# Scores and probabilities of a token-local attention laid out head, part, key head; and expert tiles of two kinds taken in turn

**Profile.** The page is one execution under the profiler, slowest core; times in us unless marked ns, Lnnn a source line. Parts: engine busy times, 40 slices in busy tenths (PEclk is TensorE's granted clock), DMA queues, the critical chain, the costliest instruction groups (busy, mean ns, idle before and its releaser), DMA issues.

```text
span 1383.7 us, 16644 instructions
## 1 busy us (share of the span) xinstructions
PE 1087.8 (79%) x5478; PEld 705.5 (51%) x5478; DVE 834.4 (60%) x1706; ACT 567.7 (41%) x983; POOL 460.9 (33%) x378
## 2 busy tenths in 40 slices
PE   3999979999999959998677976407999677797630
PEld 2466765455555335666655755303455354675520
DVE  5667645566665356766685663336978938465422
ACT  2366632455554435665436653202111124564310
POOL 1255300000000004554436550164756404654035
PEclk9999986999998569999978997757989757998775
DMA  4022200000000201222104542210111111444212
GB/s 119 1 82 72 99 1 1 2 3 2 1 1 2 62 1 31 78 75 68 32 2 132 70 94 85 72 50 0 15 8 14 16 39 26 119 70 91 101 58 70
DMA packets 97721, 64.51 MB, mean 47 GB/s; under 512 B 39888, under 2 KB 82046, under 8 KB 97662
## 3 DMA queue, kind: packets, MB, share of 16 engines
q1 hardware_dynamic: 91774, 51.70, 12.5%
q0 software_dynamic: 5888, 12.07, 5.5%
HBM read 36.74 MB, written 12.06 MB: 35 GB/s over the span
## 4 chain that ended last, share of the span: by engine, by line
PE 52%; DVE 20%; issue 10%; ACT 8%; POOL 4%; DMA 3%; SPq 2%; another core or an unknown queue 1%; DVEq 0%; POOLq 0%
PE banks L1996 9%; PE banks L1865 5%; DVE normed L1151 5%; ACT hid_high L833 4%; PE banks L1563 4%; PE banks L1564 4%; PE banks L1565 4%; PE banks L1902 4%; POOL y_rows L725 4%; PE banks L1830 3%; PE banks L1854 2%; PE banks L1604 2%; DMA spare_dl<-d_low 2%; PE banks L1765 2%; PE banks L1680 2%
## 5 line engine op out<-in xcount | busy, mean ns | idle before, releaser
L1250 DVE TENSOR_TENSOR hid_low<-hid_full,hid_high 128x512 fp32r<-128x512 f32 x136 | 94.3, 694 | 136.5 <-ACT hid_high L875 119.5
L1363 DVE TENSOR_REDUCE mx<-banks 128x1 f32<-128x384 f32 (+3 forms) x256 | 117.8, 488 | 88.2 <-PE banks L1865 87.7
L713 POOL DMA_INDIRECT x_rows<-xn_d,idx_u x120 | 126.2, 1051 | 113.4 <-PE banks L1777 46.6
L933 ACT ACTIVATE wide<-banks 128x1024 f32<-128x1024 f32 (+3 forms) x128 | 90.0, 704 | 123.3 <-PE banks L1890 123.0
L1154 DVE TENSOR_TENSOR hid_low<-normed,hid_high 120x512 fp32r<-120x512 f32 x96 | 92.0, 958 | 67.0 <-ACT hid_high L833 67.0
L1996 PE MATMUL banks<-wide,consts 128*128 128x256 f32 x256 | 121.2, 642 | 7.4 <-issue 5.7
L725 POOL DMA_INDIRECT y_rows<-y_d,pos_u x64 | 60.9, 951 | 146.5 <-DMA y_d<-y_turned 127.6
L873 ACT ACTIVATE hid_full<-banks,be1c 128x512 f32<-128x512 f32 x96 | 66.8, 696 | 80.8 <-PE banks L1565 62.9
L833 ACT ACTIVATE hid_high<-normed 120x512 fp32r<-120x512 f32 x96 | 60.7, 632 | 87.4 <-DVE normed L1151 87.2
L1865 PE MATMUL banks<-aarena 32*128 32x384 f32 (+3 forms) x256 | 93.5, 405 | 0.0
L1996 PEld LDWEIGHTS banks<-wide,consts 128*128 128x128 f32 x256 | 58.2, 229 | 65.5 <-issue 55.5
(11 more groups left out here) (278 smaller groups left out, 2642.4 us busy)
## 6 DMA issues: line engine op xcount, KB each, us to landing
warena<-in_L_ffn_w_kernel SPq DMA_DIRECT2D x32, 344.0 KB, 3.3
y_d<-y_turned SPq DMA_DIRECT2D x30, 256.0 KB
warena<-in_L_ffn_wo_kernel SPq DMA_DIRECT2D x16, 300.0 KB
spare_uh<-u_high SPq DMA_DIRECT2D x14, 256.0 KB
spare_ul<-u_low SPq DMA_DIRECT2D x14, 256.0 KB
spare_dh<-d_high SPq DMA_DIRECT2D x14, 256.0 KB
spare_dl<-d_low SPq DMA_DIRECT2D x14, 256.0 KB
u<-in_L_ffn_We SPq DMA_DIRECT2D x1, 2048.0 KB
```

Source lines behind the costliest of these rows:

```text
L713: pool.indirect_dma_start(x_t[:, v % 3, k, :], None, xn_d[:, :], bass.IndirectOffsetOnAxis(ap=idx_u[:, 4 * v + k:4 * v + k + 1], axis=0))\
L1363: ins = dve.tensor_reduce(mx[:, j % 2, qt, r:r + 1], B[g % 2][:, at:at + P * (qt + 1)], AX, ALU.max)
```

**Timings so far.**

| what | value |
|---|---|
| median of 3 runs | 1382.06 us (1378.89 to 1384.43) |
| the profiled execution, its own time | 1385.52 us |
| its span, first to last instruction | 1383.7 us |
| PE, DVE, ACT, POOL busy | 79%, 60%, 41%, 33% of the span |
| mean granted clock of PE | 0.854 of 2.4 GHz |

**Task.**

```python
def _L1_attn_ref(x, Wq, Wk, Wv, Wo, bo):
    N_HEADS = 16
    N, S, D = x.shape
    H = N_HEADS
    hd = D // H
    q = (x @ Wq.T).reshape(N, S, H, hd).transpose(0, 2, 1, 3)
    k = (x @ Wk.T).reshape(N, S, H, hd).transpose(0, 2, 1, 3)
    v = (x @ Wv.T).reshape(N, S, H, hd).transpose(0, 2, 1, 3)
    att = jnp.einsum('nqhd,nkhd->nhqk', q, k)
    att = jax.nn.softmax(att / jnp.sqrt(jnp.asarray(hd, x.dtype)), axis=3)
    out = jnp.einsum('nhqk,nkhd->nqhd', att, v).reshape(N, S, D)
    return out @ Wo.T + bo

def _L1_ffn_ref(x, Wr1, br1, Wr2, br2, Ws1, bs1, Ws2, bs2, We1, be1, We2, be2):
    I = 512
    E = 8
    K = 2
    ...
    gates = jax.nn.softmax(logits, axis=-1)
    tg, ti = jax.lax.top_k(gates, K)
    tg = jax.nn.softmax(tg / K, axis=-1)
    out = jax.nn.silu(xf @ Ws1 + bs1) @ Ws2 + bs2
    for e in range(E):
        h = jax.nn.silu(xf @ We1[e] + be1[e]) @ We2[e] + be2[e]
        w = jnp.sum(tg * (ti == e), axis=-1)
        out = out + w[:, None] * h
```

**Change tried.** Two things are changed, apart from each other.

In `mixing` the products lie as [query head, part, key head]. ACT copies k and v with one instruction, both turned so that the head is innermost (`kvT_t`), and copies of q only the 4 heads that POOL needs (`q_t`). DVE reads its 12 query heads from the PSUM bank itself, so the bank may be written again only when DVE has made its products: `queries` gains a wait for `made`. PE's 8 matmuls over the part read runs of 16 adjacent numbers. The buffer `pvs` moves from SBUF to two PSUM banks.

In `mixture1` the tiles alternate: v = 0, 2, 4, ... 14 are static, v = 1, 3, ... 13 are spare (`TILE_ORDER`), so that `FIRST_SPARE` is 5. In SP's program copy i of spare weights now stands ahead of the `y_rows` of the same tile.

```diff
--- before.py
+++ after.py
@@ -72,7 +72,22 @@
 SLOTS1 = 512
 TABLE = (STATIC + SPARE) * SLOTS1 // P
 UNITS1 = BLOCKS + STATIC + SPARE
-FIRST_SPARE = BLOCKS + STATIC
+
+TILE_ORDER = [n // 2 + STATIC * (n % 2) for n in range(STATIC + SPARE)]
+FIRST_SPARE = BLOCKS + TILE_ORDER.index(STATIC)
+
+
+def spare_of(w):
+
+    v = TILE_ORDER[w - BLOCKS] if w >= BLOCKS else 0
+    return v - STATIC if v >= STATIC else None
+
+
+def static_of(w):
+
+    return E if w < BLOCKS else TILE_ORDER[w - BLOCKS]
+
+
 PAIRS1 = TOP * TILES
 POOL_UNITS = 2
 SPARE_RING = 3
@@ -352,12 +367,11 @@
         o_all = ei_f[:, 0:TOK].rearrange("p (t c) -> p t c", t=TILES)
         o_T = over("o_T", "nm", 0, [P, 4 * P], F32)
         o_rows = ei_f[:, TOK:2 * TOK].rearrange("p (t c) -> p t c", t=TILES)
-        qk_t = eo_f[:, 0:4 * 2 * C].rearrange("p (s c) -> p s c", s=4)
-        vT_t = eo_f[:, 1024:1024 + 4 * C].rearrange("p (s d h) -> p s d h", s=4, d=HD)
+        kvT_t = eo_f[:, 0:4 * 2 * C].rearrange("p (s k d h) -> p s k d h", s=4, k=2, d=HD)
+        q_t = eo_f[:, 1024:1024 + 4 * POOL_HEADS * HD].rearrange("p (s c) -> p s c", s=4)
         sc_t = eo_f[:, 1536:1536 + 4 * NH * NH].rearrange("p (s q k) -> p s q k", s=4, q=NH)
         pr_t = eo_f[:, 2560:2560 + 4 * NH * NH].rearrange("p (s q k) -> p s q k", s=4, q=NH)
         hmax, hsum, hrec = [sb(n, [P, 4, NH]) for n in ("hmax", "hsum", "hrec")]
-        pvs = sb("pvs", [P, 2, NH, HD])
         heads_d = nc.dram_tensor("heads_d", (BATCH, NH, SEQ, HD), F32).ap()
         orec = sb("orec", [P, 16])
         otmp = sb("otmp", [P, 16, HD])
@@ -371,6 +385,7 @@
 
         pairs = [ctx.enter_context(nc.psum_tensor(f"banks{n}", [P, 2, 512], F32)) for n in range(4)]
         B = [pairs[n // 2][:, n % 2, :] for n in range(8)]
+        pvs = [B[n][:, 0:NH * HD].rearrange("p (q d) -> p q d", q=NH) for n in range(2)]
 
         def experts_of(bank, at, n):
             return bank[:, at:at + n * E].rearrange("p (t e) -> p t e", e=E)
@@ -424,12 +439,12 @@
 
         block = ctx.enter_context(nc.Block())
 
-        def head_products(u, slot, q0, q1):
+        def head_products(queries, slot, q0, q1):
 
             n = q1 - q0
-            q4 = qk_t[:, slot, 0:C].rearrange("p (q d) -> p q d", q=NH)[:, q0:q1, :].unsqueeze(2).to_broadcast([P, n, NH, HD])
-            k4 = qk_t[:, slot, C:2 * C].rearrange("p (k d) -> p k d", k=NH).unsqueeze(1).to_broadcast([P, n, NH, HD])
-            return prod[:, slot % 2, :].rearrange("p (q k d) -> p q k d", q=NH, k=NH)[:, q0:q1, :, :], q4, k4
+            q4 = queries.rearrange("p (q d) -> p q d", q=n).unsqueeze(3).to_broadcast([P, n, HD, NH])
+            k4 = kvT_t[:, slot, 0, :, :].unsqueeze(1).to_broadcast([P, n, HD, NH])
+            return prod[:, slot % 2, :].rearrange("p (q d k) -> p q d k", q=NH, d=HD)[:, q0:q1, :, :], q4, k4
 
         def expert_weights(n):
 
@@ -536,7 +551,8 @@
                 def y_rows(v):
 
                     sp.wait_ge(s["taken"], n1(s, "taken", BLOCKS + v + 1))
-                    sp.dma_start(y_d[SLOTS1 * v:SLOTS1 * v + SLOTS1, :].rearrange("(s p) c -> p s c", p=P), y_t[:, v % 2, :, :])\
+                    rows = slice(SLOTS1 * TILE_ORDER[v], SLOTS1 * (TILE_ORDER[v] + 1))
+                    sp.dma_start(y_d[rows, :].rearrange("(s p) c -> p s c", p=P), y_t[:, v % 2, :, :])\
                       .then_inc(s[f"y_out{v % 2}"], 16)
 
                 sp.wait_ge(s["spare"], n1(s, "spare", 1))
@@ -548,12 +564,12 @@
                 sp.wait_ge(s["turned"], n1(s, "turned", BLOCKS))
                 spare_weights(2)
                 for v in range(STATIC + SPARE):
+                    done = spare_of(BLOCKS + v)
+                    if done is not None and done + SPARE_RING < SPARE:
+
+                        sp.wait_ge(s["down"], n1(s, "down", BLOCKS + v + 1))
+                        spare_weights(done + SPARE_RING)
                     y_rows(v)
-                    i = v - STATIC + SPARE_RING
-                    if SPARE_RING <= i < SPARE:
-
-                        sp.wait_ge(s["down"], n1(s, "down", BLOCKS + v + 1))
-                        spare_weights(i)
 
             experts(PH[0])
 
@@ -652,7 +668,7 @@
                     if not (isinstance(u, int) and u < 2):
 
                         pool.wait_ge(s["sc_ps"], u - 1)
-                    pool.tensor_tensor(*head_products(u, j, NH - POOL_HEADS, NH), ALU.mult).then_inc(s["prod"], 1)
+                    pool.tensor_tensor(*head_products(q_t[:, j, :], j, NH - POOL_HEADS, NH), ALU.mult).then_inc(s["prod"], 1)
 
                 def weigh(u, j):
 
@@ -661,7 +677,7 @@
 
                         pool.wait_ge(s["pv_free"], u - 1)
                     p4 = pr_t[:, j, :, :].unsqueeze(2).to_broadcast([P, NH, HD, NH])
-                    v4 = vT_t[:, j, :, :].unsqueeze(1).to_broadcast([P, NH, HD, NH])
+                    v4 = kvT_t[:, j, 1, :, :].unsqueeze(1).to_broadcast([P, NH, HD, NH])
                     pool.tensor_tensor(pvp[:, j % 2, :].rearrange("p (q d k) -> p q d k", q=NH, d=HD), p4, v4, ALU.mult)\
                         .then_inc(s["pv"], 1)
 
@@ -711,7 +727,8 @@
                         pool.wait_ge(s["xt"], n1(s, "xt", v - 2))
                     for k in range(4):
                         pool.indirect_dma_start(x_t[:, v % 3, k, :], None, xn_d[:, :],
-                                                bass.IndirectOffsetOnAxis(ap=idx_u[:, 4 * v + k:4 * v + k + 1], axis=0))\
+                                                bass.IndirectOffsetOnAxis(ap=idx_u[:, 4 * TILE_ORDER[v] + k:4 * TILE_ORDER[v] + k + 1],
+                                                                          axis=0))\
                             .then_inc(s[f"xg{v % 3}"], 16)
 
                 pool.wait_ge(s["y_out0"], n1(s, "y_out0", 16 * -(-(STATIC + SPARE) // 2)))
@@ -971,9 +985,9 @@
 
                         act.wait_ge(s["pv"], u - 3)
                         act.wait_ge(s["sub"], u - 3)
-                    act.activation(qk_t[:, j, :], B[2 + j % 2][:, 0:2 * C], ACT.Copy)
-                    act.activation(vT_t[:, j, :, :].rearrange("p d h -> p h d"),
-                                   B[2 + j % 2][:, 2 * C:3 * C].rearrange("p (h d) -> p h d", h=NH), ACT.Copy)\
+                    act.activation(q_t[:, j, :], B[2 + j % 2][:, (NH - POOL_HEADS) * HD:C], ACT.Copy)
+                    act.activation(kvT_t[:, j, :, :, :].rearrange("p k d h -> p k h d"),
+                                   B[2 + j % 2][:, C:3 * C].rearrange("p (k h d) -> p k h d", k=2, h=NH), ACT.Copy)\
                        .then_inc(s["qkv"], 1)
 
                 def exponentials(u, j):
@@ -1435,13 +1450,13 @@
                 def outputs(u, j):
                     dve.wait_ge(s["pv"], u + 1)
                     p4 = pvp[:, j % 2, :].rearrange("p (q d k) -> p q d k", q=NH, d=HD)
-                    dve.tensor_reduce(pvs[:, j % 2, :, :], p4, AX, ALU.add).then_inc(s["pv_free"], 1)
+                    dve.tensor_reduce(pvs[j % 2], p4, AX, ALU.add).then_inc(s["pv_free"], 1)
 
                 def divide(u, j):
                     dve.wait_ge(s["pv_free"], u + 1)
                     r3 = hrec[:, j, :].unsqueeze(2).to_broadcast([P, NH, HD])
                     dve.tensor_tensor(o_all[:, bass.ds(u, 1), :].rearrange("p t (q d) -> p (t q) d", q=NH),
-                                      pvs[:, j % 2, :, :], r3, ALU.mult).then_inc(s["o"], 1)
+                                      pvs[j % 2], r3, ALU.mult).then_inc(s["o"], 1)
 
                 def step(u, j, score=True, exps=True, out=True):
 
@@ -1452,7 +1467,7 @@
                         if not (isinstance(u, int) and u < 2):
 
                             dve.wait_ge(s["sc_ps"], u - 1)
-                        dve.tensor_tensor(*head_products(u, j, 0, NH - POOL_HEADS), ALU.mult).then_inc(s["made"], 1)
+                        dve.tensor_tensor(*head_products(B[2 + j % 2][:, 0:(NH - POOL_HEADS) * HD], j, 0, NH - POOL_HEADS), ALU.mult).then_inc(s["made"], 1)
                     if exps:
                         dve.wait_ge(s["sc_ps"], u)
                         scores = B[4 + (j + 1) % 2][:, 0:NH * NH].rearrange("p (q k) -> p q k", q=NH)
@@ -1717,11 +1732,11 @@
...
-                    if w < FIRST_SPARE:
-                        e = E if w < BLOCKS else w - BLOCKS
+                    i = spare_of(w)
+                    if i is None:
+                        e = static_of(w)
                         wh, wl = u1h[:, e, h], u1l[:, e, h]
...
@@ -1981,7 +1996,9 @@
 
                     pe.wait_ge(ln["xt"], BLOCKS * s["half"] + t // 4 + 1)
                     if t >= 2:
+
                         pe.wait_ge(s["qkv"], t - 1)
+                        pe.wait_ge(s["made"], t - 1)
                     pe.matmul(B[2 + t % 2][:, 0:3 * C], xt_tile(t), wqkv[:, :], start=True, stop=True)\
                       .then_inc(s["qkv_ps"], 1)
 
@@ -1991,9 +2008,9 @@
                     pe.wait_ge(s["made"], u + 1)
                     if u >= 2:
```

(4 more changed lines are left out.)

17 lines of the change are left out of this document (7 added, 10 removed).

**Estimate beforehand.** It took PE's waits for spare weights to bound the mixtures, and PE and DVE, both full at 8.04 us a unit, the attention. 54.5 + 46.7 = 101.2 us off 1385.5, less 3.5 for the median, gave 1281, range 1269 to 1303.

**Outcome.** Faster: a run takes 7.1% less time than it did.

| | before | after |
|---|---|---|
| median of four runs, us | 1380.47 (1377.69 to 1384.43) | 1281.59 (1280.01 to 1288.90) |
| profiled execution: time, span, us | 1385.52, 1383.7 | 1280.49, 1278.7 |
| mean granted clock | 0.854 | 0.867 |

The ratio is 0.9292, with a 95% interval of 0.9248 to 0.9336: 98.9 us less. The forecast was 1281 in a range of 1269 to 1303. As the forecast's size was met by errors that cancelled, the parts are of more interest than the sum.

The account below looks back on a forecast made before the run.

Parts of the forecast that it names:

- The mixtures, 54.5 us: In both mixtures, PE's waits for spare weights and the low clock after them vanish: 54.5 us gained.
- PE's sums, 3.5 us: In the attention, a pass over runs of 16 takes 0.22 us instead of 0.46: 3.5 us for a unit's sums.
- DVE, 5.4 us a unit: In the attention, DVE's division falls from 2.89 to 0.25 us with an input in PSUM: 5.4 us a unit.
- a rival: In the attention, DVE reads its products slower from PSUM, its unit 7.0 us: 1298 us in all, chance 0.04.
- POOL sets the unit, 5.85 us: In the attention, POOL's two instructions and gaps of 0.04 become the longest: a unit of 5.85 us instead of 8.04.
- Output projections, 1.5 us each within 0 and 7.3: In the attention, two intervals of `weigh` with an output projection on PE run 1.5 us over each, 3.0 together.
- The clock of 0.50 in the attention: Sign of a wrong forecast: PE's clock at 0.50 in the attention, where the forecast expected 1.00.
- The norm's statistics and scaling, 2.2 each: In the attention, two intervals with DVE's work for the next norm stay 2.2 us over, 4.4 in all.
- Start and end: In the attention, the first `weigh` starts 2.4 us earlier and the end gains 0.5 us.
- the rivals: PE bound 1328 (0.08), copies late 1309 (0.06), slow PSUM reads 1298 (0.04), gathers crowded 1393 (0.02), no effect 1382 (0.01).

Follow-up runs that it names:

- e5: The changed kernel with the tiles back in the old order, eight static then seven spare, keeping SP's new queue order: 1286.05 us.
- e6: The changed kernel with alternating tiles kept, but SP's old order, the write of a tile's results ahead of the copy: 1282.55 us.
- e3: The changed kernel with the products' old layout (query head, key head, part) put back, so PE reads with a stride of 8 elements: 1321.94 us.
- e9: The changed kernel with the eight passes of a unit's sums reading the same products in eight different orders: 1293.55 us.
- e4: The changed kernel with the weighed sums (`pvs`) back in SBUF: 1308.21 us.
- e7: The changed kernel with DVE's queries read from SBUF, `q_t` holding all heads and PE's wait for `made` gone: 1292.10 us.
- e11: The changed kernel, unchanged, run once more: 1284.04 us.
- e8: The changed kernel with the matmuls of the first two output projections cut into pieces and placed behind the sums of later units: 1274.14 us.
- e2: The kernel before with the new attention layout alone, tiles and SP's queue in the old order: 1336.65 us.

**Why the prediction was right, and where not.**

The gain was forecast at 101.2 us and measured at 98.9, and the waits that the forecast named are the ones that went. That the time came within 1 us of 1281 is luck: the terms below missed by up to 8 us each, in both directions.

- **The mixtures, 54.5 us: 57.0 measured.** The size came from the turns and was good; 2.1 of the 2.5 us more lie in the last two tiles, which the sum had left out. The cause as I put it was half wrong. "With seven spare tiles in a row and three places the copies follow one another in the time of the tiles themselves" doesn't bound them: e5 leaves seven in a row and loses 4.6 us. The rows that I had read the earlier trace rows showed the cause, a copy behind a write of results, and I took the write only for what delayed the fourth copy. It closed the loop for all of them, as the turn of the tile stood behind PE's wait for the copy before. I did not price SP's new order by itself, and by e5 and e6 either of the two edits wins nearly all of the 57 us.
- **PE's sums, 3.5 us: 3.45 to 3.62.** The value of 0.22 for runs of 16 was an estimate between bounds; e3 and e9 show it, and e9 what it depends on: a pass is at full speed wherever at least two of four neighbouring numbers are read.
- **DVE, 5.4 us a unit: 5.4 of work in 5.48.** The reading that a product with both inputs in SBUF stands behind POOL's is shown by e4 and e7. DVE does not read slower from PSUM (a rival): its product takes 1.75 us throughout, and took 1.74 from SBUF in the kernel before where nothing held it (at 970.85). The 1.6 of the forecast was a little low.
- **POOL sets the unit, 5.85 us: 5.48.** Right in kind. POOL's product was taken unchanged at 1.26 and fell to 1.07 with the layout (e3 has 1.27), and the two gaps of 0.04 are none. Over 15 units this is 5.5 us to the good.
- **Output projections, 1.5 us each within 0 and 7.3: 5.7 each.** The mis-sized term, 8.4 us. It had two errors. The transposes and matmuls stand in one piece ahead of the next unit's projection, 4.6 us in e11 (964.94 to 969.57) and 5.2 in the first trace (958.43 to 963.63), and the slack of 1.2 us a unit doesn't add up over the units around it: 2.4 us are left over at full clock. And I took the clock to hold; its fall adds up to 3.3. The clock of 0.50 in the attention, which I had named as a sign of being wrong, is there in stretches behind an output projection. e8 cut the work up and got it back.
- **The norm's statistics and scaling, 2.2 each: 3.0 and 3.9.** 2.5 us more. Of these 0.7 were there before (10.98 and 10.25 us; the forecast took the second for both). PE's clock was at 0.50 in part of both intervals (1008 to 1010, 1018 to 1020), but it had been in the kernel before as well, and what this adds was not tried.
- **Start and end.** The first `weigh` came 2.9 us sooner (2.4 said), and the end behind the last one is 1.0 us shorter (0.5 said). The stretches outside the changed parts gave 6.1 us in the profiled execution; 4.6 of them lie ahead of the first mixture's turns (`turn(4)` at 756.23 against 760.89); e11, the same kernel, has this turn at 763.33, so this is no part of the change.

In all the attention gave 41.9 us instead of 46.7 and the mixtures 2.5 more. None of the rivals appeared as such: e2's attention holds without the mixtures' change, in the mixtures PE waits neither for gathered rows nor for copies, and PE's clock in the steady unit is 1.00.

**What to carry to other kernels.**

When a queue's transfer is late, ask first what stands ahead of it in its queue, which event that waits for, and whether that event waits for an earlier transfer of the same kind. Opening such a loop can be worth as much as a new schedule of the work: here either did it. When two engines show the same period, one of them may only be waiting, or both may be at their limits by accident: undo one remedy at a time. A piece of work that is inserted whole between units can't use the slack of many units (of 4.6 us 2.4 were left over here, and up to 5.7 with the clock); cut to the slack and spread over several units, it cost 0.4 us.
